# Graph attention in two layers: 8-bit masks, 20 dense and 44 sorted tiles, and an unpack of four chunks at a time

### What does this kernel compute?

```python
h = jnp.maximum(_layernorm(x, axis=-1), 0.0)
x = x + _L0_gnn_ref(h, adj, W, a)          # Wh = h @ W; softmax over e_left + e_right where adj; leaky_relu
h = jnp.maximum(_layernorm(x, axis=-1), 0.0)
x = x + _L1_gnn_ref(h, adj, a)

def _L1_gnn_ref(h, adj, a):
    d = h.shape[1]
    h1 = h @ a[:d]
    h2 = h @ a[d:]
    e = jax.nn.leaky_relu(h1 + h2.T, negative_slope=0.01)
    attention = jnp.where(adj > 0, e, NEG_BIG)
    attention = jax.nn.softmax(attention, axis=1)
    return attention @ h
```

### Which lines change?

Masks are 8-bit floats, two to a 16-bit word, so the unpack needs 8 operations where it had 16, each on two bits of a word at once; the packing weights are permuted to suit. Both the packed first-layer mask and the second layer's masks take half the bytes. The ring of second-layer masks has 8 chunks and an unpack fills four of them (`UB`). The number of dense tiles falls from 24 to 20, so five groups are dense and 44 tiles are sorted and gathered. A few engine-side semaphore increments are added behind waits.

```diff
-ND = 24
+ND = 20
...
+    HALF = BITS // 2
+    PAIR = 0x0101
...
-            adj_f = sb("adj_f", [P, 2, N], f16)
-            adjT = sb("adjT", [P, 2, T, P], u16)
-            adjT_h = adjT[:, :, :, :].bitcast(f16)
+            adj_f = sb("adj_f", [P, 2, N], f8)
+            adjT = sb("adjT", [P, 2, T, P // 2], u16)
+            adjT_h = adjT[:, :, :, :].bitcast(f8)
...
+                        act.sem_inc(quarters_seen, 1)
                         nc.scalar.activation(adj_f[:, b, q * QC:(q + 1) * QC], adj_i[:, q, :],
-                                             ACT.Copy).then_inc(conv_done, 1)
+                                             ACT.Copy, saturate=False).then_inc(conv_done, 1)
...
-                    for k in range(BITS):
+                    for k in range(HALF):
                         dst = adjT[:, b, :, k * WPB:(k + 1) * WPB]
-                        if k <= 14:
-                            i = nc.vector.tensor_scalar(dst, words, 1 << k, 14 - k, ALU.bitwise_and,
+                        if k <= 6:
+                            i = nc.vector.tensor_scalar(dst, words, PAIR << k, 6 - k, ALU.bitwise_and,
                                                         ALU.logical_shift_left)
...
                         pe.wait_ge(conv_done, t * Q + q + 1)
+                        pe.sem_inc(quarters_due, 1)
...
-        UB = 2
+        UB = 4
...
-            adjp = sb("adjp", [P, 2, UB * CB, GC], u16)
-            adjp_h = adjp[:, :, :, :].bitcast(f16)
-            adjn = sb("adjn", [P, 2, CB, GC], u16)
-            adjn_h = adjn[:, :, :, :].bitcast(f16)
-            adjn_b = adjn[:, :, :, :].bitcast(bf16)
+            adjp = sb("adjp", [P, 2, UB * CB, GC // 2], u16)
+            adjp_h = adjp[:, :, :, :].bitcast(f8)
+            adjn = sb("adjn", [P, 2, CB, GC // 2], u16)
+            adjn_h = adjn[:, :, :, :].bitcast(f8)
+            adjn_b = adjn[:, :, :, :].bitcast(f8e5)
...
                         i = nc.scalar.activation(adjn_b[:, c % 2, jb, :], h1bc[:, g2, :], ACT.Relu,
-                                                 scale=-BIG, bias=nh2[:, j:j + 1])
+                                                 scale=-BIG, bias=nh2[:, j:j + 1], saturate=False)
...
-                    for k in range(BITS):
+                    for k in range(HALF):
                         dst = adjp[:, c // UB % 2, :, :].rearrange("p t (g i) -> p t g i", g=G)\
                             [:, :, :, k * WPB:(k + 1) * WPB]
                         src = words[:, c % (NC // 2) * CB:(c % (NC // 2) + UB) * CB, :, :]
...
                         pe.wait_ge(pos_ready, n + 1)
+                        pe.sem_inc(masks_seen, 1)
...
-    pack_w[rows, rows % 8] = 2.0 ** (rows // 8)
+    pack_w[rows, rows // 2 % 8] = 2.0 ** (rows // 16 + 8 * (rows % 2))
```

More of the change, by code:

```diff
@@ L53, in two_layer_graph_attention @@
     f32, f16 = mybir.dt.float32, mybir.dt.float16
-    bf16, u16, i32 = mybir.dt.bfloat16, mybir.dt.uint16, mybir.dt.int32
+    u16, i32 = mybir.dt.uint16, mybir.dt.int32
+    f8, f8e5 = mybir.dt.float8e4, mybir.dt.float8e5
     ALU = mybir.AluOpType
@@ L233, in two_layer_graph_attention @@
             conv_done = sem("conv_done")
+            quarters_seen = sem("quarters_seen")
+            quarters_due = sem("quarters_due")
+            masks_due = sem("masks_due")
+            keys_due = sem("keys_due")
             pack_done = sem("pack_done")
@@ L554, in take_packed @@
                     words = pk[:, pb, :].rearrange("p (t w) -> p t w", w=WPB)
-                    for k in range(BITS):
+                    for k in range(HALF):
                         dst = adjT[:, b, :, k * WPB:(k + 1) * WPB]
-                        if k <= 14:
-                            i = nc.vector.tensor_scalar(dst, words, 1 << k, 14 - k, ALU.bitwise_and,
+                        if k <= 6:
+                            i = nc.vector.tensor_scalar(dst, words, PAIR << k, 6 - k, ALU.bitwise_and,
                                                         ALU.logical_shift_left)
                         else:
-                            i = nc.vector.tensor_scalar(dst, words, 1 << k, k - 14, ALU.bitwise_and,
+                            i = nc.vector.tensor_scalar(dst, words, PAIR << k, k - 6, ALU.bitwise_and,
                                                         ALU.logical_shift_right)
@@ L838, in keys @@
                         pe.wait_ge(keys_used, t - 1)
+                    pe.sem_inc(keys_due, 1)
                     nc.tensor.matmul(kps[b][:, :], ones[:, :], keypos[:, :], start=True, stop=False)
@@ L871, in aggregate @@
                         pe.wait_ge(ysb_ready, t - 1)
+                    pe.sem_inc(masks_due, 1)
                     for jb in range(T):
@@ L1044, in two_layer_graph_attention @@
             unit_used = sem("unit_used")
+            halves_seen = sem("halves_seen")
+            banks_seen = sem("banks_seen")
+            masks_seen = sem("masks_seen")
             pos_taken = sem("pos_taken")
@@ L1188, in signs @@
                         act.wait_ge(unit_used, u - RB + 1)
+                        act.sem_inc(halves_seen, 1)
                     for jb in range(h * HB, (h + 1) * HB):
@@ L1343, in unpack @@
                         src = words[:, c % (NC // 2) * CB:(c % (NC // 2) + UB) * CB, :, :]
-                        if k <= 14:
-                            i = nc.vector.tensor_scalar(dst, src, 1 << k, 14 - k, ALU.bitwise_and,
+                        if k <= 6:
+                            i = nc.vector.tensor_scalar(dst, src, PAIR << k, 6 - k, ALU.bitwise_and,
                                                         ALU.logical_shift_left)
                         else:
-                            i = nc.vector.tensor_scalar(dst, src, 1 << k, k - 14, ALU.bitwise_and,
+                            i = nc.vector.tensor_scalar(dst, src, PAIR << k, k - 6, ALU.bitwise_and,
                                                         ALU.logical_shift_right)
@@ L1513, in group @@
                                                        g * G - G + i + 1)
+                                            pe.sem_inc(banks_seen, 1)
                                     for s in range(2):
```

### Where does the old version spend its time?

One profiled execution on the slowest core, in us unless ns is written; L12 is line 12 of the kernel. 1 busy time (PEld: TensorE's weight loads), 2 busy tenths in 40 slices (PEclk: granted clock), 3 DMA queues, 4 the chain that ended last, 5 costly groups with the idle time before them and its releaser, 6 DMA issues. The chain is left out here.

```text
span 2143.8 us, 55289 instructions
## 1 busy us (share of the span) xinstructions
PE 1967.8 (92%) x21675; PEld 1678.6 (78%) x21675; DVE 1335.3 (62%) x5301; ACT 1001.2 (47%) x1394; POOL 690.7 (32%) x475
## 2 busy tenths in 40 slices
PE   6979999999999999999399996777898999999988
PEld 5948888888888888887288885566787788878876
DVE  5475765667676566666043443788766667666765
ACT  4676444443544444364155541756343344344433
POOL 0000000000000000002400001888888887878884
PEclk9989999999999999999599998898999999989999
DMA  7129668766776876697188872545233433324332
GB/s 254 59 104 354 253 221 304 258 233 253 281 272 229 295 256 247 239 354 267 56 302 294 294 231 74 123 112 144 70 98 87 103 82 93 85 63 100 94 79 54
DMA packets 142801, 395.14 MB, mean 184 GB/s; under 512 B 23682, under 2 KB 96708, under 8 KB 109860
## 3 DMA queue, kind: packets, MB, share of 16 engines
q1 hardware_dynamic: 117204, 336.61, 44.3%
q0 software_dynamic: 25424, 56.42, 11.4%
HBM read 353.51 MB, written 39.45 MB: 183 GB/s over the span
## 5 line engine op out<-in xcount | busy, mean ns | idle before, releaser
L876 PE MATMUL banks<-HV,adjT 128*128 128x257 f16 x8192 | 978.7, 280 | 45.0 <-issue 37.6
L876 PEld LDWEIGHTS banks<-HV,adjT 128*128 128x128 f16 x8192 | 807.7, 100 | 199.6 <-issue 50.5
L1515 PE MATMUL banks<-Vp,adjp 128*128 128x257 f16 x3072 | 604.0, 278 | 82.1 <-DVE Vn L1327 40.3
L1515 PE MATMUL banks<-Vn,adjn 128*128 128x257 f16 x3072 | 602.7, 278 | 8.1 <-issue 7.6
L1156 POOL DMA_INDIRECT gat<-h_of_layer,rec x383 | 564.9, 1475 | 122.0 <-issue 110.8
L398 ACT ACTIVATE adj_f<-adj_i 128x2048 f16<-128x2048 int32 x256 | 473.5, 1897 | 3.4 <-DMA adj_i<-in_adj 3.2
L1515 PEld LDWEIGHTS banks<-Vp,adjp 128*128 128x128 f16 x3072 | 300.9, 99 | 142.8 <-DVE adjp L1367 51.1
L1191 ACT ACTIVATE adjn<-h1bc,nh 128x512 bf16<-128x512 f32 x384 | 253.5, 714 | 286.2 <-PE banks L1515 202.4
L1515 PEld LDWEIGHTS banks<-Vn,adjn 128*128 128x128 f16 x3072 | 302.3, 99 | 60.9 <-issue 12.8
L387 POOL DMA_INDIRECT sorted_lists<-rec,rank x40 | 39.2, 981 | 894.4 <-DVE rank L795 882.6
L457 ACT ACTIVATE std<-mv,eps 128x1 f32<-128x1 f32 x64 | 18.9, 295 | 408.0 <-DVE mv L610 395.9
(11 more groups left out here) (155 smaller groups left out, 1398.5 us busy)
## 6 DMA issues: line engine op xcount, KB each, us to landing
adj_i<-in_adj SPq DMA_DIRECT2D x256, 1024.0 KB
h_of_layer<-hh SPq DMA_DIRECT2D x64, 129.0 KB, 3.6
hs<-h_of_layer SPq DMA_DIRECT2D x64, 129.0 KB
HV<-in_x SPq DMA_DIRECT2D x8, 1024.0 KB, 11.8
xt<-in_x SPq DMA_DIRECT2D x64, 128.0 KB, 5.5
packed_adj<-pk SPq DMA_DIRECT2D x64, 128.0 KB, 5.7
x_after_layer<-x SPq DMA_DIRECT2D x64, 128.0 KB, 3.5
gat<-h_of_layer,rec POOLq DMA_INDIRECT x383
```

The source lines that it names most:

```text
L876: last = nc.tensor.matmul(acc[b][:, 0:DV], adjT_h[:, b, jb, :], V0[:, jb, s, 0:DV], start=(jb == 0 and s == 0), stop=(jb == T - 1 and s == 1))
L1515: mm = nc.tensor.matmul(bank[2 * i + part][:, 0:DV], m[:, i * P:(i + 1) * P], V[:, j, s, 0:DV], start=(j == 0 and s == 0), stop=(j == T - ...
```

### What were the times without the change?

| What | Value |
|---|---|
| median of 3 runs (lowest, highest) | 2143.95 us (2135.55, 2152.88) |
| the profiled execution's own time, its span | 2145.61 us, 2143.8 us |
| busy: TensorE, VectorE, ScalarE, GpSimd | 1967.8, 1335.3, 1001.2, 690.7 us |
| chain that ended last: gathers L1156, matmuls L1515 | 14%, 13% of the span |
| scatter-adds L1147 | 40, mean 2122 ns |
| matmuls from 1500 to 2000 us | 4076, TensorE busy 470.7 of 500 us |

### Faster or slower?

Run time went up by 1.3%.

The changed kernel takes 2173.4 us (median of 10 runs, 2157.36 to 2190.88) against 2142.13 us for the kernel before in as many: ratio 1.0134, 95% interval 1.0103 to 1.0165. It is slower by 1.3%. The profiled execution has a span of 2174.6 us, 30.8 us more than before.

A forecast was written before the change was run, and what follows sets the result against it. GpSimd was taken to set the second layer's pace and TensorE to be busy throughout the first. The terms gave 2144 - 71 + 13 = 2086 us, with shorter mask waits 2080 us, between 2035 and 2125.

The forecast's parts named there:

- the gathers lose their blocking: Second layer, GpSimd: blocking by VectorE's mask operations falls in proportion, from 221 to about 95 us, 126 us less.
- The number of gathers that four more sorted tiles add: Second layer, GpSimd: 38 more gathers, which with four more scatter-adds cost 55 us.
- the first layer: First layer, TensorE busy throughout: four more sorted tiles, at 19.1 us instead of 15.9 us each, cost 13 us.
- Loading 8-bit weights: First layer, TensorE: loading weights in 8 bits neither helps nor hurts.
- TensorE's part of the second layer: Second layer: TensorE needs about 4 x 118 + 170 = 642 us for five groups, below GpSimd's 706 us.
- GpSimd's 706 us: Second layer: GpSimd's time after the change, still above TensorE's 642 us.
- GpSimd's saving: Second layer: 126 us less blocking against 55 us for added gathers and scatter-adds, net -71 us.
- The other side: Second layer: blocking does not shrink, gathers stay at 1475 ns, about 2234 us; slower by over 1% had chance 0.08.
- the very gather used for their price: Second layer, GpSimd: gather starting at 1707.40, 3.82 us under VectorE's xor and unpack, against 0.95 us undisturbed.

### Why was the prediction wrong?

**The main cause.** With 8-bit masks GpSimd can issue its indirect gathers back to back, one in 1.25 us, and beside such a run, when it lasts, TensorE starts its instructions at a fraction of the usual rate: in the worst stretch 32 matmuls in 20 us, where 183 fit. It doesn't start at once: from 2084 to 2092 us TensorE still did 39 and 36 matmuls in 4 us beside gathers just as dense, and then 5. In the second layer TensorE's idle time without a visible cause (the profile's "issue") rose from 67.1 to 287.6 us, its two queues (matmuls and weight loads) added up; on the matmul queue alone it rose from 21.1 to 112.4 us. With all but the first gathers left out the sum of the two was 31.8 us and the kernel took 1988.99 us; with the gathers kept but spaced at 1.58 us by a small memset (8-bit masks, old split of 24 and 40 tiles) it was 16.2 us and the ratio to the kernel before 0.9848, against 1.0219 for the same kernel without the memset. The old masks' long VectorE operations had spaced the gathers by accident (1475 ns each on average, 1155 ns after), and the change took the spacing away. The changed kernel itself, with its 20 and 44 tiles, was not run with the memset.

**Right: the gathers lose their blocking.** The prediction had the blocking of gathers and scatter-adds fall from 221 to about 95 us. Measured from the means: 420 x (1155 - 950) ns = 86 us for the gathers and 44 x (1671 - 1630) ns = 2 us for the scatter-adds, 88 us in all. The number of gathers that four more sorted tiles add was right too: 37 (38 forecast). The Trainium skill says, in "SBUF — State Buffer", section "SBUF: two separate sides", that while VectorE runs an operation in a two-port mode GpSimd can't write DMA descriptors. The traces agree that VectorE holds GpSimd up: a gather of 0.95 us takes 3.82 us under an xor and an unpack before, and 1.19 us under a mask operation of 0.69 us after; in which mode these operations ran no trace shows.

**Right: the first layer.** Four more tiles with neighbour lists were to cost 13 us; the second layer's first matmul moved from 1346.5 to 1359.7 us. Loading 8-bit weights was to do nothing: 8192 matmuls kept TensorE busy for 978.7 us before and 980.5 us after.

**Wrong: TensorE's part of the second layer.** The prediction gave TensorE 4 x 118 + 170 = 642 us for five groups, below GpSimd's 706 us, and so took GpSimd's saving as the kernel's. That sum assumed that TensorE's pace doesn't depend on how fast the gathers come. It does, and GpSimd no longer sets the pace: the chain that ended last goes through its gathers for 4% of the span, where it was 14%, and through TensorE's matmuls for 24%, where it was 13%. From 1560 us to the end the four looped groups took 607 us for 4096 matmuls, 148 ns each, where 472 us were forecast; before, 5130 matmuls took 626 us, 122 ns each; without the gathers 4111 took 470 us, 114 ns each, which comes to 468 us for 4096, within a few microseconds of the forecast. Of what the gathers cost those four groups, 78 us are time in which the matmul queue is idle (88 us of 607 with them, 10 of 470 without) and the rest, 59 us, is longer busy time, at a mean granted clock of 0.90 where it was 0.99. The first group took 201 us (1359 to 1560) instead of 170; there the chain of waits goes from 1427 to 1545 us through GpSimd's gathers, as 116 of the 420 gathers are laid beside that group. The second layer came out 17.6 us longer instead of 71 us shorter.

**The other side was named with the wrong mechanism.** The prediction's way to a slower kernel was that gathers stay at 1475 ns and the kernel takes 2234 us. The gathers did become shorter; the kernel became slower because they did.

**What could have been seen.** The trace before had the signs: 67.1 us of idle time on TensorE ended by issue alone, and next to the very gather used for their price (1700 to 1704 us, windows of 4 us before) 20 matmuls where 39 fit, in a stretch where TensorE has no wait on record but issue. The first row has four gathers and full pace, so only several windows in order show it:

```profile
1688.00:1692.00 4.00, 4.00 (x39) 3.49 (x37) 3.24 (x19) 1.78 (x4) 3.08 (x4) 1.00 0.37 99
...
1700.00:1704.00 4.00, 2.70 (x20) 1.79 (x20) 0.00 (x0) 0.32 (x1) 3.37 (x3) 1.00 0.51 85
```

**The parts of the change.** The 8-bit masks and the unpack of four chunks alone cost 2.2% (1.0155 to 1.0282), the split of 20 and 44 tiles alone 0.7% (1.0037 to 1.0103), both 1.3% (1.0103 to 1.0165). Whether one dense group less is a gain once the 8-bit masks are there isn't shown, as the first and the last interval overlap. With the split alone, and masks still in 16 bits, TensorE's idle time without a visible cause was 149.5 us: the stall needs dense gathers, not 8-bit masks. The unpack of four chunks was not run by itself.

**What stays open.** The runs show that TensorE is held up by the instruction and not by the column (one matmul of 512 columns for two of 257: 28 matmuls in the 20 us in which there were 32), that the gathers' rate causes it, and that neither their bytes (gathers of half a row: 275.0 us of issue idle) nor TensorE's own code do. On which piece of the chip the two meet isn't shown. An obvious guess is that TensorE waits while the code of its loop is loaded again in each round. The runs speak against it. With the 512-column matmuls the loop has half the instructions, and from 1700 to 2000 us the queue that brings TensorE's code (q8, below) moved no packet; yet TensorE fell there too, from 21 matmuls in 4 us to 5, with no wait on record but issue:

```profile
1780.00:1784.00 4.00, 4.00 (x21) 1.81 (x19) 1.54 (x4) 1.33 (x2) 3.16 (x3) 1.00 0.41 101
...
1796.00:1800.00 4.00, 2.25 (x5) 0.42 (x5) 0.00 (x0) 0.45 (x1) 2.04 (x3) 0.50 0.50 134
```

These stalls are shorter: 55.8 us of issue idle in those 300 us, where the changed kernel has 85.8 us from 1720 to 2000 us.

### What carries over to other kernels?

Price an engine that is made faster also by what it will do to others: when an engine that was held up starts to run without a break, look in the trace for stretches in which it already did, and see how the other engines fared there. Here idle time ended by "issue" on TensorE, together with runs of GpSimd gathers 1.25 us apart, is the sign, and a pause of some 0.35 us after each gather turned a loss of 2.2% into a gain of 1.5% (with 24 dense and 40 sorted tiles). Here a faster mask and a slower gather belong in one change.

### What did the runs show of the hardware?

- Gathers of 128 rows 1.25 us apart, when they last, hold TensorE to some 5 to 10 matmuls (and as many weight loads) in 4 us; at 1.58 us apart it runs at full pace, 183 in 20 us. No run has a spacing between the two. The DMA share hardly differs (0.42 and 0.39 in those windows); with gathers of half a row it was 0.26 and the stall stayed.
- In a stall instructions start one or a few at a time, and the starts lie about 0.71 us apart, as in these rows of the timeline after (rows of TensorE, some between them left out):

```profile
1584.10 0.38 PE L1532 MATMUL banks<-Vn,adjn 128*128 128x257 f16 x1
...
1584.81 0.10 PEld L1532 LDWEIGHTS banks<-Vn,adjn 128*128 128x128 fp8e4 x1 [0.85 <-issue]
...
1585.53 0.10 PEld L1532 LDWEIGHTS banks<-Vn,adjn 128*128 128x128 fp8e4 x1 [0.38 <-issue]
...
1586.24 0.38 PE L1532 MATMUL banks<-Vn,adjn 128*128 128x257 f16 x1 [0.60 <-issue]
```

- The profile has two instruction queues, q8 and q14. Over the four looped groups of the changed kernel (1560 to 2167 us) q8 moved 39 packets of 16 KB, 8 to 11 a group, and with one matmul of 512 columns for two of 257 (1555 to 2099 us) it moved 5, while q14 moved 16 in both (DMA queues: packets, MB, share; first the changed kernel):

```profile
q8 instruction: 39, 0.64, 0.4%
q14 instruction: 16, 0.13, 0.1%
```

```profile
q8 instruction: 5, 0.08, 0.1%
```

So q8 brings TensorE's instructions, and a loop of 512 matmuls and 512 weight loads is not loaded again in each round where one of 1024 and 1024 is. In the first layer, from 200 to 900 us, q8 moved 2 packets. The Trainium skill says, in "Runtime: NRT & Kernel Launch", section "Instruction fetch mechanics", that TensorE holds 2048 instructions, that they are refilled in blocks of 16 KiB by DMA, and that what it costs to go from one block to the next is mostly hidden. The trace agrees with the blocks' size and with the room for 2048, as 1024 matmuls, 1024 weight loads and the waits beside them are more than that; and the refill is hidden without the gathers (31.8 us of issue idle). Beside the gathers no late block is seen: from 1580 to 1600 us, in a stall, neither queue moved a packet, and TensorE was back at 39 matmuls in 4 us (1604 to 1608 us) before the next packet of q8, between 1610 and 1612 us.
- The granted clock falls in the stalls too, to 0.56 between 1580 and 1600 us, and to 0.50, the 1.2 GHz level, in some windows of 4 us. It comes after the stall and not before it: between 1568 and 1580 us matmuls were already few at a clock of 1.00.

```profile
1568.00:1572.00 4.00, 2.26 (x16) 1.11 (x15) 1.60 (x5) 0.00 (x0) 3.39 (x3) 1.00 0.23 63
...
1576.00:1580.00 4.00, 2.84 (x22) 1.92 (x20) 0.84 (x2) 2.12 (x5) 3.04 (x4) 1.00 0.40 107
```
